# One bank for the turn of du, and another timetable for the casts of late weights, in a selective-scan layer on eight cores

**Profiler page.** The page is one execution under the profiler, slowest core; times in us unless marked ns, Lnnn a source line. Parts: engine busy times, 40 slices in busy tenths (PEclk is TensorE's granted clock), DMA queues, the critical chain, the costliest instruction groups (busy, mean ns, idle before and its releaser), DMA issues.

```text
span 3062.7 us, 56767 instructions; the slowest of 8 cores (3046.3 to 3062.7 us)
## 1 busy us (share of the span) xinstructions
PE 2476.4 (81%) x16928; PEld 1259.4 (41%) x16928; DVE 2810.0 (92%) x1826; ACT 2245.2 (73%) x3006; POOL 2470.3 (81%) x1203
## 2 busy tenths in 40 slices
PE   4768887887788888877888888777588888889997
PEld 1323444444334444444344444443344444444443
DVE  3888999999999999999999999999899999998855
ACT  3448888788888888788888888888677776655643
POOL 1337999999989999999899999998799999974300
PEclk9987999999979999999699999996799999999999
DMA  8843222113232111122221221222655553437542
GB/s 225 274 124 80 88 62 65 56 60 102 63 87 90 59 55 63 56 86 71 85 92 54 65 66 52 85 77 64 191 132 133 160 135 91 119 118 239 179 142 86
DMA packets 304259, 316.24 MB, mean 103 GB/s; under 512 B 119930, under 2 KB 226458, under 8 KB 303517
## 3 DMA queue, kind: packets, MB, share of 16 engines
q1 hardware_dynamic: 299806, 299.49, 33.3%
q0 software_dynamic: 4160, 13.12, 1.4%
HBM read 209.48 MB, written 103.06 MB: 102 GB/s over the span
## 4 chain that ended last, share of the span: by engine, by line
issue 29%; DVE 28%; PE 19%; ACT 12%; DMA 7%; POOL 3%; SPq 1%; DVEq 1%; ACTq 0%; POOLq 0%
DVE hb L1700 23%; ACT da L1454 4%; PE psP L1231 4%; PE psb L1114 3%; PE psP L1198 3%; PE psY L1130 2%; POOL prod L1934 2%; PE psP L1188 2%; DMA wstage<-w_in 2%; DMA uc<-u_hbm 1%; ACT uc L1430 1%; DVE cacc L1615 1%; ACT L1454 1%; DVE ybf L1672 1%; PE psG L1005 1%
## 5 line engine op out<-in xcount | busy, mean ns | idle before, releaser
L1934 POOL TENSOR_TENSOR prod<-hb,warena 128x1024 bf16<-128x1024 bf16 x960 | 2049.1, 2160 | 171.4 <-DVE hb L1700 143.6
L1454 ACT ACTIVATE da<-dt,acol 128x1024 f32<-128x1024 f32 x1024 | 1169.9, 1148 | 451.7 <-DVE hb L1700 443.3
L1700 DVE TENSOR_TENSOR_SCAN hb<-da,hstate,psb 128x1024 bf16<-128x1024 f32 x512 | 1156.1, 2330 | 28.7 <-PE psb L1114 22.3
L1700 DVE TENSOR_TENSOR_SCAN hb<-da,psb 128x1024 bf16<-128x1024 f32 x512 | 1127.7, 2265 | 46.0 <-PE psb L1114 41.3
L1114 PE MATMUL psb<-warena,dut 128*128 128x128 bf16 x8192 | 662.5, 227 | 301.3 <-DVE hb L1700 283.2
L1114 PEld LDWEIGHTS psb<-warena,dut 128*128 128x128 bf16 x8192 | 520.3, 101 | 702.4 <-issue 663.8
L1130 PE MATMUL psY<-prod,ident 128*128 128x512 bf16 x2048 | 650.0, 401 | 36.1 <-DVE ybf L1672 32.7
L1005 PE MATMUL psG<-xb,wsl 128*128 128x512 bf16 x1536 | 406.4, 385 | 15.3 <-ACT dut L1376 9.3
L1005 PEld LDWEIGHTS psG<-xb,wsl 128*128 128x128 bf16 x1536 | 149.9, 99 | 212.0 <-issue 44.3
L1022 PE MATMUL psG<-xip,csl 128*128 128x512 bf16 x768 | 210.4, 392 | 22.5 <-ACT zpre L1416 11.5
L1051 PE MATMUL psG<-xb,wsl 128*128 128x512 bf16 x768 | 191.8, 383 | 6.7 <-ACT dt L1336 4.5
(11 more groups left out here) (141 smaller groups left out, 2580.1 us busy)
## 6 DMA issues: line engine op xcount, KB each, us to landing
wsl<-w_hbm SPq DMA_DIRECT2D x96, 256.0 KB, 3.2
wsl<-y_hbm SPq DMA_DIRECT2D x96, 256.0 KB, 3.6
wstage<-w_in SPq DMA_DIRECT2D x16, 1024.0 KB, 15.3
usb<-u_hbm SPq DMA_DIRECT2D x64, 256.0 KB, 3.0
zsb<-z_hbm SPq DMA_DIRECT2D x64, 256.0 KB, 3.9
y_hbm<-ybf SPq DMA_DIRECT2D x64, 256.0 KB, 2.8
Lt<-x_tm SPq DMA_DIRECT2D x32, 512.0 KB, 5.0
out_tm<-Lt SPq DMA_DIRECT2D x32, 512.0 KB, 3.2
```

What stands on the lines that cost most here:

```text
L1454: e.activation(out=da[i % NDA][:, :], in_=dt32[g % 2][:, :], func=AF.Exp, scale=acol[:, dc * 16 + n:dc * 16 + n + 1]).then_inc(s_da, 1)
L1700: e.tensor_tensor_scan(hb[Q % 2][:, (n % GN) * SH:(n % GN + 1) * SH], da[i % NDA][:, :], psb[i % 2][:, :], hstate[:, col:col + 1] if sh el ...
L1934: e.tensor_tensor(prod[i % NPR][:, :], hb[(i // GN) % 2][:, n % GN * SH:(n % GN + 1) * SH], warena[:, 16384 + n * SH:16384 + (n + 1) * SH] ...
```

**Old kernel.**

| what | value |
|---|---|
| time of the profiled execution | 3064.09 us |
| its span, slowest core | 3062.7 us |
| mean granted TensorE clock of that core | 0.936 |
| PE busy | 2476.4 us (81%) |
| DVE busy | 2810.0 us (92%) |
| ACT busy | 2245.2 us (73%) |
| POOL busy | 2470.3 us (81%) |
| scans with a carried state (L1700), 512: busy, mean of one, idle before | 1156.1 us, 2330 ns, 28.7 us |
| scans from zero (L1700), 512: busy, mean of one, idle before | 1127.7 us, 2265 ns, 46.0 us |
| evictions of turned du (L1376), 128 of 128 x 512: median of one | 587 ns |

**Task.**

```python
xz = x @ in_proj_w                                  # x: 16 x 2048 x 1024
xi, z = split(xz, 2)                                # 2048 channels each
xi = silu(causal_conv4(xi))
x_dbl = xi @ x_proj_w                               # 64 for dt, 16 for B, 16 for C
dt = softplus(x_dbl[..., :64] @ dt_proj_w + dt_proj_b)
for t in range(2048):                               # per channel d and state n (16 states)
    h[d, n] = exp(dt[t, d] * A[d, n]) * h[d, n] + dt[t, d] * u[t, d] * B[t, n]
    y[t, d] = sum_n h[d, n] * C[t, n] + u[t, d] * D[d]
new = (y * silu(z)) @ out_proj_w
fg = sigmoid(x @ fg_w + fg_b)
x = layernorm(x + fg * x + (1 - fg) * new)
x = layernorm(x + (x @ We + be) * max_softmax(x @ Wg + bg))
```

**Modification.** The eight 128 x 128 pieces of du are turned by bf16 transposes into one bank, read as bf16, where before they were matmuls against the identity into the float32 of two banks. ScalarE takes the bank out in one pass of 1024 columns, where it made two of 512. Each block has one turn of `TURN` fewer. Of the 64 casts, the first 16 stay at units 1 to 16 of the last segment, the next 16 come at every second unit from 36 on, the last 32 at every third from 68 on (the loads are at those units, the casts five later).

```diff
--- before.py
+++ after.py
@@ -98,8 +98,7 @@
 TURN["bt", 0, 0] = len(TURN)
 for half in range(8):
     TURN["c", 0, half] = len(TURN)
-for hh in range(2):
-    TURN["tr", 0, hh] = len(TURN)
+TURN["tr", 0, 0] = len(TURN)
 todo_list = {}
 
 
@@ -116,8 +115,7 @@
             for hh in range(2):
                 put(("c", seg, 2 * row + hh), [base + n], [1])
         if n == 9 and g + 1 < NU:
-            for hh in range(2):
-                put(("tr", g + 1, hh), [base + n], [4])
+            put(("tr", g + 1, 0), [base + n], [8])
             if blk == 14 and nxt < NSEG:
                 put(("bt", nxt, 0), [base + n], [8])
         if blk == 15 and nxt < NSEG and n >= 7 and n != 9:
@@ -157,7 +155,8 @@
                 held = []
 
 LAST = (NSEG - 1) * NDC * N
-CASTW = {LAST + (1 + k if k < 32 else 40 + 4 * (k - 32)): k for k in range(64)}
+CASTW = {LAST + (1 + k if k < 16 else 36 + 2 * (k - 16) if k < 32 else 68 + 3 * (k - 32)): k
+         for k in range(64)}
 
 SLICES, LOADW, LOADC = [], {}, {}
 for seg in range(1, NSEG):
@@ -961,14 +960,13 @@
                          dtx[seg % 2][:, hh * CS:(hh + 1) * CS],
                          start=True, stop=True).then_inc(s_gmm, 1)
 
-            def turn_du(g, hh):
-
-                out = bank(TURN["tr", g, hh])
+            def turn_du(g):
+
+                out = bank(TURN["tr", g, 0])[:, :].bitcast(BF16)
                 e.wait_ge(s_du, g + 1)
-                for k in range(4):
-                    mm = e.matmul(out[:, k * 128:(k + 1) * 128],
-                                  du[:, (4 * hh + k) * 128:(4 * hh + k + 1) * 128],
-                                  ident[:, :], start=True, stop=True)
+                for k in range(NTB):
+                    mm = e.transpose(out[:, k * 128:(k + 1) * 128],
+                                     du[:, k * 128:(k + 1) * 128], ident[:, :])
                 mm.then_inc(s_gmm, 1)
 
             def turn_bc(seg):
@@ -1085,7 +1083,7 @@
                     if kind == "dt":
                         raw_dt(of, j)
                     elif kind == "tr":
-                        turn_du(of, j)
+                        turn_du(of)
                     elif kind == "bt":
                         turn_bc(of)
                     elif kind == "c":
@@ -1106,7 +1104,7 @@
                 g, n = divmod(i, N)
                 seg = g // NDC
                 if n == 0:
-                    e.wait_ge(s_gev, TURN["tr", g, 1] + 1)
+                    e.wait_ge(s_gev, TURN["tr", g, 0] + 1)
                 if n % 4 == 0 and g % NDC == 0:
                     e.wait_ge(s_diag, 4 * seg + n // 4 + 1)
                 wait(e, s_scan, i - 1)
@@ -1146,8 +1144,7 @@
             turn_bc(0)
             for half in range(8):
                 spread_c(0, half)
-            for hh in range(2):
-                turn_du(0, hh)
+            turn_du(0)
             for i in range(NU * N + LAG):
                 if i < NU * N:
                     drive(i)
@@ -1373,7 +1370,7 @@
                     take_dt(of, j)
                 elif kind == "tr":
                     wait(e, s_bmm, N * (of - 1))
-                    e.activation(out=dut[of % 2][:, half], in_=src[:, :],
+                    e.activation(out=dut[of % 2][:, :], in_=src[:, :].bitcast(BF16),
                                  func=AF.Copy).then_inc(s_gev, 1)
                 elif kind == "bt":
                     wait(e, s_diag, 4 * of)
@@ -1442,8 +1439,7 @@
             take("bt", 0, 0)
             for half in range(8):
                 take("c", 0, half)
-            for hh in range(2):
-                take("tr", 0, hh)
+            take("tr", 0, 0)
             e.wait_ge(s_aneg, 1)
             for g in range(NU):
                 seg, dc = divmod(g, NDC)
@@ -1920,7 +1916,7 @@
                 e.wait_ge(s_ul[g % 2], 16 * (g // 2 + 1))
                 e.wait_ge(s_dt, g + 1)
                 if g > 0:
-                    e.wait_ge(s_gmm, TURN["tr", g - 1, 1] + 1)
+                    e.wait_ge(s_gmm, TURN["tr", g - 1, 0] + 1)
                 e.tensor_tensor(du[:, :], dt32[g % 2][:, :], u_sb[g % 2][:, :],
                                 ALU.mult).then_inc(s_du, 1)
 
```

**After the run.** Run time went down by 1.0%.

The kernel after took 3026.08, 3026.5 and 3029.71 us, with a fourth run at 3102.52 us; before took 3059.28 and 3059.29 us, with two more at 3120.46 and 3126.6 us. The long runs, in which the granted clock of some cores was lower (0.887 to 0.905 in that of 3102.52 us, 0.940 to 0.947 in the other three after), are left out here and in every experiment. The ratio of the others is 0.9896, 95% interval 0.9867 to 0.9925: some 33 us, or 1.0%, faster.

A forecast was written before the change was run, and what follows sets the result against it. The prediction took VectorE's back-to-back scans to bound the kernel. It took 9 us (turn of du) plus 7 us (casts), 16 us, off the profiled 3064 us, giving 3048 us, range 3033 to 3108 us.

The forecast's parts named there:

- 9 us from the turn of du: Turn of du in one bank: second half's wait for the other bank goes, 0.6 to 1.1 us in 10 to 15 blocks.
- 7 us from the casts: States loading y and its weights: with late-weight casts moved away, most of 8.5 us of scan waits goes, counted as 7.
- That VectorE bounds the kernel: VectorE runs 1024 scans back to back, about 2.3 us each, some 2500 us; idle before them 75 us.
- only what a scan waits for counts: TensorE (81% busy), ScalarE (73%) and GpSimd (81%) have slack; work taken off counts only where a scan waited for it.
- the two places where the time would come from: The turn of du, 9 us, and the states in which y and its weights are loaded, 7 us.
- a gain of 0.6 to 1.1 us in 10 to 15 blocks is some 9 us: At the turn of du, all eight transposes follow at once, so scans there get their input sooner; some 9 us.
- its chief risk: Wide eviction of du holds its bank; next piece makes a scan per block 0.3 us late, 19 us in 64 blocks.
- Two evictions become one that costs about the same: ScalarE at the turn of du: one eviction of twice the width costs about the same, so it gains next to nothing.
- With no cast queued behind the loads of y, 7 of the 8.5 us that two scans waited go: States loading y and its weights: scans waited 5.1 us for a decay and 3.4 us for TensorE; 7 us counted.
- The upper part: Range up to 3108 us, wide upward because the times before already spread from 3059 to 3127 us.

**Why the prediction was right in direction and short in size.**

The prediction was 3048 us, a gain of 16 us: 9 us from the turn of du and 7 us from the casts. Measured were about 3026.5 us, a gain of some 33 us. That VectorE bounds the kernel, that only what a scan waits for counts, and the two places where the time would come from were right. The size was half of what it should have been.

**Main cause of the outcome.** In each block du of the next block was turned in two halves, in two banks, and the second half had to wait until ScalarE had taken out the tenant of the second bank. Where ScalarE was late from a batch of silus, TensorE, which works in order, then held back the state products for the next scan. In one bank the turn waits for an earlier eviction only, and the piece behind it does not wait for du's own eviction. The turn alone, with the casts as before, takes the first three half sequences from 1875.7 to 1849.4 us, 26 us, and the kernel to 3034.06 us (one run). With the kernel after made to wait for both banks again they take 1874.8 us, and with the piece behind the turn made to wait for du's eviction again, 1885.0 us. Of the gain there 19.0 us came in nine blocks, those with a batch of silus at state 8 (blocks 6, 7 and 11 of each of the first three half sequences). The other part of the outcome are the casts: moved alone, they gave 8.9 us in the last half sequence.

**The step that failed: "a gain of 0.6 to 1.1 us in 10 to 15 blocks is some 9 us".** The term measures 24.9 us. It was sized from one block, block 6 of the second half sequence, where the prediction gave 1.1 us and the scan came 1.28 us sooner (1.69 to 0.41 us late), and from TensorE's waits at the turn, 14.0 us in 9 places and 6.8 us in 6. Of these 15 waits six, 10.3 us, belong to the first half of the turn and are still there after the change; the nine that went come to 10.5 us. So the places were too many, and the gain in each was far too low. The one block was a mild one: the clock stayed at 1.00 in it, and it got 1.3 us shorter. The nine blocks with silus at state 8 went from 355.7 to 336.7 us, 2.1 us each; the other 39 gave the remaining 5.9 us. Two things were left out:

- The granted clock. In block 6 of the first half sequence TensorE stood idle for 1.77 and 1.14 us with 0.38 us of work between, and over the 8 us from the end of the first wait the clock was 0.79 in the mean, which is between its two levels of 1.2 and 2.4 GHz (0.5 and 1.0); after the change it was 1.00 in the same states. With the waits left as they were and TensorE filled with matmuls of zeros, the nine blocks took 350.2 us: 0.6 of the 2.1 us a block. The Trainium skill, "TensorE: Matmul & The Clock Gate", section "A second HAM failure mode: psum-queue depth-cycling", tells of a kernel in which short idle times between groups of matmuls that cycle through PSUM banks make the clock go back and forth. The trace before agrees in 45 of 72 cases (nine blocks on eight cores); in the others, one with idle times of 1.59 and 1.14 us among them, the clock stayed at 1.00.
- The piece behind the turn. Before the change TensorE waited for an eviction of du in 30 places, 25.6 us, and the sum had no term for it. Putting such a wait back alone (du taking up two turns, the transposes free) made the first three half sequences 1885.0 us, slower than before; there the piece waits for an eviction twice as wide. The prediction named something near this as its chief risk: a wide eviction that holds its bank and makes one scan of every block 0.3 us late, 3083 us in all. The wide eviction stayed harmless because the next piece uses the other bank. The gain of one wait could not be counted without the other.

**Two evictions become one that costs about the same: right.** One pass is 1004 ns in the median, two were 587 ns each and 1.07 us together where they stood back to back. It gives ScalarE 0.07 us a block; no run shows what that alone does for the scans.

**With no cast queued behind the loads of y, 7 of the 8.5 us that two scans waited go: right in cause, low on the slowest core.** Moving the casts alone gained 8.9 us in the last half sequence in the median of the cores (615.9 to 607.0), 13 us on the core of the page (619.6 to 606.5 us). The scan lateness there was not only the two longest waits, 5.1 and 3.4 us; 0.75 us behind the first and 1.33 us in VectorE's gating of y followed from them. With the 7 casts loaded at units 17 to 23 left in place and the later ones moved, the last half sequence took the same, 606.7 us.

**Range.** It went from 3033 to 3108 us. The three runs compared lie 3 to 7 us below its lower end, so it was drawn too high there. About 5 us of the distance to 3048 us are not the change's: the sum started from the profiled execution, 3064.09 us, and the two runs compared took 3059.3 us. The upper part was room for the spread of the times; the fourth run, 3102.52 us, lies in it.

**What to carry to other kernels.**

When work of several kinds goes through two banks in a fixed order, look at each tenant from both sides: which eviction it waits for, and who waits for its own. Using one bank fewer can be worth more than the work that it saves, and with a wait left on one side the gain can be gone: here 1874.8 and 1885.0 us, against 1875.7 before and 1850.8 with neither. Size such a gain from all the places where a scan (or whatever bounds the kernel) was late behind it, in the block times, and not from one place; an in-order engine passes one wait on to the next state, and a slower clock can come behind it.

**What was not expected of the hardware.**

- Two idle times of TensorE, 1.77 and 1.14 us, 0.38 us of matmuls between them, came with a mean granted clock of 0.79 over the 8 us from the end of the first. Matmuls with a stationary tile of zeros in those gaps kept it at 1.00. In another block 1.59 and 1.14 us left it at 1.00.
- Transposes and plain matmuls of the same shape take the same time: 219 ns in the median for both, 0.61 us for eight in a row.
- A switch of ScalarE's tables costs its load and no more: in block 6 of the first half sequence before, a load of 1.28 us starts at 484.45 us and the next activation at 485.75 us. The activation ahead of it ends at 484.44 us. The Trainium skill, "ScalarE: Activation LUTs", section "What ACT_TABLE_LOAD costs", gives about 1283 ns for the load and a drain of about 1380 ns beside it. The load here is as long, and the trace shows no such drain; the measurement decides.
